# Identity turns of TensorE moved and added in the tail of an attention, state-space and expert kernel

### What is the reference?

```python
x = x + xattn(layernorm(x), ctx, mask, Wq, Wk, Wv, Wo)      # 16 heads on 8 K/V heads, 2048 context rows
x = x + ssm(layernorm(x), in_proj, conv, A_log, D, dt_bias, norm_w, out_proj)
#   proj = x @ in_proj.T -> z, xBC, dt; xBC = silu(conv4(xBC)); scan over blocks of 64
#   y = y * silu(z); y = y / sqrt(mean(y*y) + 1e-5) * norm_w; y @ out_proj.T
x = x + moe(layernorm(x), gate_w, w1, w2, sw1, sw2)         # 16 experts in 4 groups, 2 chosen, one shared
#   scores = sigmoid(x @ gate_w.T); h = silu(x @ w1[e]); out += combine[e] * (h @ w2[e])
```

### What was edited?

It puts identity turns at five further places: two between the first and second half of the convolution's turns, one behind the product of B and C, two behind the squares' sum, two behind the variance's products and eight ahead of the turns of the hidden activations. The 10 ahead of the variance become 11, the 5 ahead of the gate become 2.

```diff
--- before.py
+++ after.py
@@ -57,7 +57,7 @@
 HT_GROUP = (0, 1, 2, 2, 3, 3)
 EPS = 1e-5
 
-WARM_START, WARM_FOLD, WARM_OUT, WARM_SSM, WARM_TURN, WARM_MOE = 14, 4, 6, 17, 5, 10
+WARM_START, WARM_FOLD, WARM_OUT, WARM_SSM, WARM_TURN, WARM_MOE, WARM_PARTS, WARM_VAR, WARM_ACTS = 14, 4, 6, 17, 2, 11, 2, 2, 8
 
 
 def cross_attention_ssm_moe(nc, x, live_row, ctx, ctx_t, mask, wqk, wvo, wv_t, win_t, small_by_row, small_by_head, wout_t, w1, w2, out):
@@ -721,12 +721,15 @@
             last.then_inc(z_ps, 1)
 
             for half in range(2):
+                if half == 1:
+                    keep_clock(misc_ps, 2)
                 pe.wait_ge(taps, (12, 16)[half])
                 for j in (2 * half, 2 * half + 1):
                     last = nc.tensor.transpose((tr_ps[:, 0] if half == 0 else misc_ps[:])[:, j % 2 * P:(j % 2 + 1) * P], conv[:, j], ident[:])
                 last.then_inc(xh_ps, 1)
             pe.wait_ge(xc_ok, 1)
             nc.tensor.matmul(tr_ps[:, 1, 0:OWN], xc[:, 0], xc[:, 1, 0:OWN], start=True, stop=True).then_inc(g_ps, 1)
+            keep_clock(sc_ps[:, 2], 1)
 
             def head_sums(h, moving, begins, ends):
                 j, k = divmod(h, NH // NJ)
@@ -754,6 +757,7 @@
             for j in range(NJ):
                 last = nc.tensor.matmul(misc_ps[MINE, 0:1], ysq[:, j * OWN:(j + 1) * OWN], ones[:, 0:1], start=(j == 0), stop=(j == NJ - 1))
             last.then_inc(ss_ps, 1)
+            keep_clock(sc_ps[:, 2], WARM_PARTS)
             pe.wait_ge(part_o_ok, 1)
             nc.tensor.matmul(sc_ps[MINE, 0, D:2 * D], fold4, o_parts[:], start=True, stop=True).then_inc(o_ps, 1)
 
@@ -762,6 +766,7 @@
             for g in range(G):
                 last = nc.tensor.matmul(misc_ps[g * OWN:(g + 1) * OWN, NH:NH + 1], ident[MINE, MINE], mv[MINE, 1:2], start=True, stop=True)
             last.then_inc(var_ps, 1)
+            keep_clock(sc_ps[:, 2], WARM_VAR)
             pe.wait_ge(xn_ok, 3)
             for k in range(KT):
                 last = nc.tensor.transpose(tr_ps[:, 0, k * OWN:(k + 1) * OWN], xc3[MINE, k * P:(k + 1) * P], ident[MINE, MINE])
@@ -787,6 +792,8 @@
                         last = nc.tensor.matmul(sc_ps[g * OWN:(g + 1) * OWN, 1 + c, 0:CUT[c + 1] - CUT[c]], x3T[:, k, g],
                                                 w1_sb[:, k, g, CUT[c]:CUT[c + 1]], start=(k == 0), stop=(k == KT - 1))
                 last.then_inc(h_ps, 1)
+            keep_clock(tr_ps[:, 0], WARM_ACTS)
+
             def turn_hidden(c):
                 rows = min(P, HQ - c * P)
                 pe.wait_ge(hs_ok[0], min(c + 1, 2))
```

### What did one profiled run look like?

How to read it: one execution, slowest core, us unless ns; L and a number is a source line. 1 busy time by engine, 2 the same in 40 slices (tenths; PEclk the granted TensorE clock), 3 DMA queues, 4 the chain that set the end, 5 groups by cost and what they waited for, 6 DMA issues and landing times.

```text
span 180.0 us, 3189 instructions; the slowest of 8 cores (177.2 to 180.0 us)
## 1 busy us (share of the span) xinstructions
PE 172.6 (96%) x1183; PEld 146.8 (82%) x1183; DVE 118.1 (66%) x386; ACT 103.1 (57%) x180; POOL 53.5 (30%) x71
## 2 busy tenths in 40 slices
PE   5999999999999999999999999999999999999972
PEld 5868888979888988888889889888889898976540
DVE  0589993695779487839684876678584554833541
ACT  2375855848474648565855667475648701854530
POOL 2103998070008201900370055007303051321100
PEclk9999999999999999999999999999999999975999
DMA  4997999704000400040004001100202960000000
GB/s 128 223 272 210 329 340 317 256 10 146 0 2 4 139 7 0 5 146 0 0 0 148 2 0 39 39 0 0 75 0 91 361 253 0 4 0 0 4 0 7
DMA packets 5523, 15.99 MB, mean 89 GB/s; under 512 B 772, under 2 KB 1796, under 8 KB 5124
## 3 DMA queue, kind: packets, MB, share of 16 engines
q1 hardware_dynamic: 5332, 15.46, 27.4%
q10 hardware_dynamic: 176, 0.33, 0.6%
HBM read 15.76 MB, written 0.03 MB: 88 GB/s over the span
## 4 chain that ended last, share of the span: by engine, by line
PE 88%; DVE 5%; DMA 2%; ACT 1%; issue 1%; POOL 1%; DVEq 0%; POOLq 0%
PE tr_ps L473 16%; PE pv_ps L486 15%; PE sc_ps L457 8%; PE sc_ps L461 8%; PE sc_ps L458 8%; PE pv_ps L492 7%; PE misc_ps L439 4%; PE sc_ps L486 2%; DMA x_sb<-in_x 2%; PE misc_ps L446 2%; PE sc_ps L529 2%; PE sc_ps L803 2%; PE sc_ps L696 2%; PE misc_ps L409 1%; PE misc_ps L408 1%; PE misc_ps L410 1%
## 5 line engine op out<-in xcount | busy, mean ns | idle before, releaser
L827 ACT CAST pt<-tr_ps 128x512 fp32r<-128x512 f32 x64 | 36.7, 588 | 43.6 <-PE tr_ps L473 43.5
L1062 DVE TENSOR_TENSOR pt<-tr_ps,pt 128x512 fp32r<-128x512 f32 x64 | 43.4, 688 | 15.5 <-ACT pt L827 15.5
L1051 DVE CUSTOM_DVE_ANT_0 probs<-sc_ps,pen 128x512 f32<-128x512 f32 x63 | 42.4, 686 | 15.9 <-issue 15.9
L486 PE MATMUL pv_ps<-pt,ctx_hi 128*128 128x512 f32 x112 | 43.8, 417 | 0.0
L473 PE MATMUL tr_ps<-ident,probs 128*128 128x128 f32 x256 | 37.4, 273 | 0.1
L473 PEld LDWEIGHTS tr_ps<-ident,probs 128*128 128x128 f32 x256 | 30.6, 141 | 6.1 <-issue 1.0
L832 ACT ACTIVATE probs<-probs,nmax 128x2048 f32<-128x2048 f32 x16 | 32.2, 2009 | 2.0 <-DVE nmax L1056 1.4
L492 PE MATMUL pv_ps<-pt,ctx_lo 128*128 128x256 f32 x112 | 31.3, 280 | 0.0
L457 PE MATMUL sc_ps<-ctxT_hi,qk_hi 128*128 128x512 f32 x63 | 28.3, 450 | 0.0
L338 POOL TENSOR_TENSOR outT_lo<-outT,outT_hi 128x256 fp32r<-128x256 f32 x7 | 5.1, 731 | 77.7 <-ACT outT_hi L840 77.7
L461 PE MATMUL sc_ps<-ctxT_hi,qk_lo 128*128 128x512 f32 x63 | 24.8, 394 | 0.0
(11 more groups left out here) (233 smaller groups left out, 235.9 us busy)
## 6 DMA issues: line engine op xcount, KB each, us to landing
w_sb<-in_w SPq DMA_DIRECT2D x1, 3072.0 KB, 12.2
w_sb<-in_w SPq DMA_DIRECT2D x1, 2992.0 KB, 20.5
wvo_sb<-in_wvo SPq DMA_DIRECT2D x8, 320.0 KB, 3.4
wqk_sb<-in_wqk SPq DMA_DIRECT2D x7, 320.0 KB, 5.8
win<-in_win_t SPq DMA_DIRECT2D x1, 1288.0 KB, 12.1
ctxT_raw<-in_ctx_t SPq DMA_DIRECT2D x4, 256.0 KB, 6.7
wout<-in_wout_t SPq DMA_DIRECT2D x1, 512.0 KB, 8.4
wqk_sb<-in_wqk ACTq DMA_DIRECT2D x1, 320.0 KB, 4.0
```

What stands on the lines that cost most here:

```text
L486: nc.tensor.matmul(pv_bank(s).rearrange("p (z h t) -> p z h t", z=2, h=2)[:, :, heads], ctx_hi[:, t], pt[s % 2][:, t].rearrange("p (z h t) ...
L827: nc.scalar.copy(pt[(m // 2) % 2][:, 4 * g:4 * g + 4, c:c + P], tr_ps[:, g % 2].rearrange("p (s t) -> p s t", s=4)).then_inc(turned_hi, 1)
L1051: nc.vector.tensor_tensor_reduce(probs[:, n % 2, js], score_bank(n, j), pen[:, js], SCALE, -3e38, ALU.add, ALU.max, mx[:, n % 2, j:j + 1]) ...
L1062: nc.vector.tensor_tensor(buf[:, t4, 2 * P + c:3 * P + c], tr_ps[:, g % 2].rearrange("p (s t) -> p s t", s=4), buf[:, t4, c:c + P].bitcast ...
```

### How long did it take before?

| | |
|---|---|
| median of 3 runs | 181.66 us (179.61 to 182.27) |
| profiled execution, its own time | 181.68 us |
| its span on the slowest core (core 3) | 180.0 us |
| spans of the eight cores | 177.2 to 180.0 us |
| PE (matmul) busy | 172.6 us, 96% |
| PEld (weight load) busy | 146.8 us, 82% |
| DVE (VectorE) busy | 118.1 us, 66% |
| ACT (ScalarE) busy | 103.1 us, 57% |
| POOL (GpSimd) busy | 53.5 us, 30% |
| chain that ended last | PE 88%, DVE 5%, DMA 2% |

### What was expected?

The tail was taken as latency-bound, the slowest core setting the time; the change sums to +0.15 us, that is nothing, at full clock, so without a fall 178.1 + 1.7 = 179.8 us, range 178.9 to 181.9 us.

### Faster or slower?

The edit saved 0.6% of the run time.

| | before | after |
|---|---|---|
| median of 20 runs | 181.5 us | 180.0 us |
| ratio to before | | 0.994, 95% interval 0.9916 to 0.9963 |
| profiled execution, its own time | 181.68 us | 179.81 us |
| its slowest core | 180.0 us | 178.1 us |

The account below looks back on a forecast made before the run.

Parts of the forecast that it names:

- the time is set by the slowest core: Whole kernel: core 3, whose clock fell, spans 180.0 us, core 1 178.1 us; without a fall 178.1 + 1.7 = 179.8 us.
- The price of a fall: Core 3 at half clock from 161 to 164 us: the fall costs about 1.9 us.
- the three turns less ahead of the gate: Ahead of the gate, five turns become two; they lie on the path and give back 0.42 us.
- denser work behind the sparse stretch: Fall at about 160 us: denser work makes falls rare enough to leave the median, chance 0.6, 179.8 us; otherwise near 181.8.
- The sum at full clock: Whole change without clock falls: -0.4 us at the gate plus 0.55 us for added turns, +0.15 us, that is nothing.
- The price of a turn: TensorE's identity turns: 0.14 us each at full clock, 0.24 us each at half clock.
- the added turns: Eight turns at the convolution, behind it, at the squares and last norm: 1.1 us, estimated half hidden, so 0.55 us.
- The one at the norm is not hidden: Last norm: the added turn lies on the path, since ten turns already outlast the statistics, which ended at 165.30 us.
- eight turns fit ahead of the activations' turns: Ahead of the hidden activations' turns: eight turns take 1.1 us and fit TensorE's 1.17 us of idle time.
- The slow side: Clock falls anyway: turns at 0.24 us, eight outlast their gap by 0.7 us, rest adds 0.6: 183.0 us; slower chance 0.03.

Follow-up runs that it names:

- the change without its early turns: Kernel after, less its two turns between the convolution's halves and the one behind the product of B and C: 182.12 us, ratio 1.0011.

### Why was the prediction right, and the step that missed?

The main cause: in about half of its runs (35 of 71) the kernel before had at least one core whose TensorE clock fell to half, for about 6.8 us from the head sums of the state-space stage on, by the two profiles that hold such a core (the other fallen cores have the same mean clock over their span, 0.981, but no trace). A fallen core spans 179.9 us where the others span 177.8 us (medians), and the time is that of the slowest core. With the change no core fell in 19 runs. Adding two identity turns between the halves of the convolution's turns, and nothing else, took 180.05 us, ratio 0.9959 (0.9929 to 0.9988), with no fall in 12 runs; so did one turn there (179.95 us, 0.9960, no fall in 12). The rest of the change without the turns at the convolution took 182.12 us, ratio 1.0011, with a fall in 6 of 10 runs counted.

Point by point:

- **That the time is set by the slowest core, and that it is about 2 us longer when a clock falls.** Right. Runs of the kernel before without a fall had a median of 180.01 us (36 runs) beside 179.99 us with the change, and its 35 runs with a fall 181.67 us. The fall is not the only thing that does this: in four of the 36 runs without one, a core took 179.2 to 179.8 us at a mean clock of 0.997 to 1.000, and the run 180.95 to 181.58 us.
- **The price of a fall, put at 1.9 us from the spans of two cores.** Right in kind, slightly low: 2.1 us by the medians of the spans, and 2.34 us between two cores of one execution from the convolution's turns to the gate (the kernel with only the three turns less ahead of the gate: 9.41 us on the fallen core, 7.07 on one at full clock).
- **That denser work behind the sparse stretch keeps the clock up, with a chance of 0.6.** Right, and stronger than forecast: falls did not become rare but stopped: none in 19 runs. The reason that was given, sparse work ahead of the fall, is not enough by itself: all eight cores of the profile before were busy only 0.81 to 0.91 us of the microsecond from 158 to 159 us, and one fell. The forecast credited the change as a whole; the runs credit the turns at the convolution alone. Eight turns alone in the longest gap of the tail, 1.17 us, left it at 181.42 us, ratio 1.0011, with falls in 8 of 12 runs.
- **The sum at full clock, -0.4 + 0.55 = +0.15 us.** The total was near (measured -0.02 us on a core at full clock in both traces), but both terms were mis-sized, by about as much, so the near total is in part luck. The price of a turn was taken as 0.14 us, a fifth of the time of five; but five take 0.77 us and two 0.44, ten 1.31 and eleven 1.42, so one turn more adds 0.11 us. The three turns less ahead of the gate gave 0.21 us where 0.42 was forecast: on core 6 it is 1.53 us from the turn of xc to the up projection before and 1.32 after. With them alone, runs without a fall had a median of 179.74 beside 179.97 us, which agrees, though it rests on five runs. The turns now end when x3T, the gate's input, is only just there: its copy ends at 165.59 us and the first weight load of the gate starts at 165.65, so part of the saving turns into a wait. And the added turns cost 0.19 us on this path, all of it up to the turn of xc (8.01 to 8.20 us behind the start of the z projection), not 0.55.
- **The step that missed: the turn added ahead of the last norm's variance was put on the path, "The one at the norm is not hidden: the ten already outlast the statistics".** It was read from core 3, the fallen one, where ten turns take 2.40 us and end behind the statistics. At full clock they take 1.31 us, starting at 162.78 us on core 6, and end at about 164.09 us, and the statistics end at 164.11 us. The eleventh fits but for 0.04 us: the variance's products moved from 7.62 to 7.66 us behind the start of the z projection. A cost at full clock was read from a half-clock stretch.
- **That eight turns fit ahead of the activations' turns.** Right: from the start of the up projection to the turns it is 3.90 us before (166.08 to 169.98) and 3.89 us after (166.20 to 170.09).
- **The slow side, 183.0 us with a fall in spite of the change.** It did not come about; no core fell. In the change without its early turns, in which cores do fall, a fallen core spanned 180.45 us (median of six) where one of the kernel before spans 179.9, so the turns in and behind a fallen stretch cost about 0.5 us there, against 1.3 us forecast for the whole change. Of those, 0.7 us were for eight turns at half clock ahead of the activations' turns, which was misread: on core 3 of the profile before, the granted clock was back at 1.00 from 168 to 170 us, ahead of that gap.

Which core fell differed from run to run of one kernel; each of the eight did at some time. The Trainium skill (TensorE: Matmul & The Clock Gate, section What's actually happening) says that the window in which the chip judges TensorE's activity is free-running and does not start with the kernel. That would fit: the same instructions would meet it at another phase on each core and in each run. The same section knows two levels, half and full; the fallen stretches here read 0.50 and the rest of the tail 1.00. No run here could set that phase, so that it is the phase was argued, not shown.

What stays open: why one turn is enough while TensorE waits for the taps, and two are needed 0.8 us later. The runs show a margin of one turn (0.11 us), not what is counted. That the turns work by delaying what follows is spoken against by the traces: one turn in the wait delayed nothing (1.16 us from the convolution's turns to the head sums, 1.15 before) and no core fell in 12 runs; one behind the product delayed them to 1.27 us, and cores fell in 9 of 12.

### What carries over to other kernels?

When a kernel's times stand in two groups, look at the granted clock of each core in each run before looking at the path: here a change that is worth nothing at full clock lowers the median by 1.5 us, because the slowest of eight cores decides. Then find the stage ahead of the fall and try one or two dummy products there, not in the longest gap, and count the falls over a dozen runs. And read durations of TensorE's work from a core at full clock.

### What did the runs show of the hardware?

- The clock fell where TensorE's only matmul idle time was 0.18 us, in a stretch of narrow products (32 columns) and turns, and did not fall around the 1.17 us of idle time ahead of the activations' turns in any profile. With two turns behind the product the 0.18 us stayed, and no core fell in 12 runs. The length of one gap does not tell where the clock falls.
- A single identity turn in the wait for the taps, 0.11 us of TensorE's time in a kernel of 180 us, took the share of runs with a fall from about half to none of 12.
- Mostly one core fell in a run: 47 fallen cores in 35 runs of the kernel before, ten runs with more than one.
- A mean clock of 0.990 instead of 0.981, half the loss, was read on four cores in the twelve runs with eight turns ahead of the activations' turns, on one core in the ten runs of the change without its early turns and on one in the 71 runs of the kernel before. These cores spanned 178.6 to 179.5 us. No profile holds one, so where in the kernel that was is not known.
- Two of the 19 runs of the changed kernel took 180.99 and 180.92 us with one core at 179.3 and 179.2 us and a clock of 1.000, and four of the 36 runs of the kernel before without a fall were like them. The cause is not known.
